# A graph kernel on TensorE: projecting a group three groups behind its sum instead of two

### Which function is being tuned?

```python
def _layernorm(x, axis=-1, eps=1e-05):
    m = jnp.mean(x, axis=axis, keepdims=True)
    v = jnp.var(x, axis=axis, keepdims=True)
    return (x - m) / jnp.sqrt(v + eps)

# x (100000, 128) f32; src, dst (50000,) i32; W (128, 128), b (128,), agg_weight (1,)
edge_index = jnp.stack([src, dst])
row, col = (edge_index[0], edge_index[1])
messages = jnp.einsum('ei,oi->eo', x[col], W) + b
out = jax.ops.segment_sum(messages * agg_weight, row, num_segments=x.shape[0])
x = _layernorm(x + out, axis=-1)
```

### What was edited?

TensorE's list interleaves `project` with a lag of three groups instead of two. Nothing else is changed.

```diff
@@ -752,7 +752,7 @@
                                                 skip_group_check=True)
                     last.then_inc(s_out, 1)
 
-                rounds([(aggregate, 0), (project, 2)])
+                rounds([(aggregate, 0), (project, 3)])
```

### What does the profiler show before the change?

One profiled execution on the slowest core, in us unless ns is written; L12 is line 12 of the kernel. 1 busy time (PEld: TensorE's weight loads), 2 busy tenths in 40 slices (PEclk: granted clock), 3 DMA queues, 4 the chain that ended last, 5 costly groups with the idle time before them and its releaser, 6 DMA issues.

```text
span 1002.6 us, 23002 instructions
## 1 busy us (share of the span) xinstructions
PE 802.3 (80%) x7923; PEld 572.9 (57%) x7925; DVE 753.4 (75%) x2446; ACT 646.1 (64%) x1603; POOL 536.4 (54%) x551
## 2 busy tenths in 40 slices
PE   5777688687878688888789779878888878888886
PEld 4634344444444466666657566666666666666665
DVE  8786567676766487787778678788778777878777
ACT  0355566666661367777767677767767766777768
POOL 2045445455445556665665656656566556566550
PEclk9878777878879799999999998999999999989989
DMA  2011112010001166666666575666666566566664
GB/s 66 23 28 39 45 43 55 23 33 25 23 19 44 42 182 193 197 212 193 192 190 201 183 223 175 193 204 190 197 198 204 183 207 191 181 197 216 181 199 161
DMA packets 79577, 139.15 MB, mean 139 GB/s; under 512 B 18344, under 2 KB 19380, under 8 KB 79462
## 3 DMA queue, kind: packets, MB, share of 16 engines
q1 hardware_dynamic: 62566, 110.59, 32.8%
q0 software_dynamic: 16896, 27.09, 12.2%
HBM read 85.64 MB, written 51.87 MB: 137 GB/s over the span
## 4 chain that ended last, share of the span: by engine, by line
PE 46%; DVE 15%; ACT 15%; issue 14%; another core or an unknown queue 10%; DMA 0%; SPq 0%; ACTq 0%; POOL 0%; DVEq 0%; POOLq 0%
PE bank L751 13%; PE bank L662 9%; ACT y L1125 8%; PE bank L725 4%; PE bank L721 4%; PE bank L723 4%; DVE stats L1007 3%; PE bank L735 3%; ACT aggT L1110 2%; PE bank L748 2%; ACT same_hi L1066 2%; DVE sel L991 2%; PE bank L577 2%; DVE rest L989 2%
## 5 line engine op out<-in xcount | busy, mean ns | idle before, releaser
L553 POOL DMA_INDIRECT xg<-in_x,table x411 | 407.8, 992 | 271.6 <-issue 103.5
L1125 ACT ACTIVATE y<-h,shift,rstd 128x128 f32<-128x128 f32 x778 | 319.4, 483 | 25.6 <-DVE shift L1018 12.3
L751 PE MATMUL bank<-wT,aggT 128*128 128x128 f32 x1568 | 241.5, 298 | 9.8 <-issue 9.6
L1000 DVE TENSOR_TENSOR h<-bank,xt 128x512 f32<-128x512 f32 x196 | 134.8, 688 | 147.9 <-remote 79.6
L751 PEld LDWEIGHTS bank<-wT,aggT 128*128 128x128 f32 x1568 | 201.3, 200 | 42.2 <-issue 29.7
L1110 ACT COPY aggT<-bank 128x512 f32<-128x512 f32 x196 | 112.5, 574 | 143.0 <-remote 110.5
L721 PE MATMUL bank<-sel,xg 128*128 128x397 bf16 (+52 forms) x720 | 189.6, 275 | 13.2 <-issue 12.8
L723 PE MATMUL bank<-sel,rest 128*128 128x397 bf16 (+52 forms) x720 | 195.7, 273 | 3.5 <-issue 3.3
L510 POOL DMA_INDIRECT place_scratch<-word_col,place_row x117 | 121.2, 1036 | 130.7 <-DVE place_row L888 85.1
L725 PE MATMUL bank<-sel,xl 128*128 128x397 bf16 (+52 forms) x720 | 186.4, 272 | 5.3 <-issue 5.0
L662 PE MATMUL bank<-oh_t,oh_s 128*128 128x411 bf16 x548 | 138.6, 414 | 12.1 <-issue 6.4
(11 more groups left out here) (145 smaller groups left out, 799.0 us busy)
## 6 DMA issues: line engine op xcount, KB each, us to landing
xt<-in_x SPq DMA_DIRECT2D x195, 256.0 KB
out<-y SPq DMA_DIRECT2D x195, 256.0 KB
xg<-in_x,table POOLq DMA_INDIRECT x411
hi_row<-hi_scratch SPq DMA_DIRECT2D x50, 128.0 KB
place_scratch<-word_col,place_row POOLq DMA_INDIRECT x117
place_scratch<-scattered SPq DMA_DIRECT2D x1, 411.0 KB, 3.5
scattered<-place_scratch SPq DMA_DIRECT2D x1, 411.0 KB, 2.9
oh_hiT<-ages SPq DMA_DIRECT2D x25, 4.0 KB
```

Of the source, the lines that this page charges most:

```text
L553: nc.gpsimd.indirect_dma_start(out=xg[:, XG_HOME[k]], out_offset=None, in_=x, in_offset=bass.IndirectOffsetOnAxis(ap=table[:, k, 0:1], axis=0)
L751: last = nc.tensor.matmul(OUT[u % RO][:, nodes[j]], aggT[:, u % RO, nodes[j]], wT[:], start=False, stop=True, skip_group_check=True)
L1000: V.tensor_tensor(h[:, u].rearrange("p j d -> p (j d)"), OUT[u % RO][:], xt[:, u].rearrange("p j d -> p (j d)"), ALU.add).then_inc(s_h, 1)
L1125: nc.scalar.activation(y[:, u, j], h[:, u, j], ACT.Identity, bias=shift[:, u, j:j + 1], scale=rstd[:, u, j:j + 1]).then_inc(s_y, 1)
```

### How long did it take before?

| | before |
|---|---|
| median of 3 runs (lowest to highest), us | 1002.35 (1001.08 to 1004.07) |
| profiled execution, us | 1004.35 |
| its span, us | 1002.6 |
| busy share of the span: PE / DVE / ACT / POOL | 80% / 75% / 64% / 54% |
| chain that ended last, by engine | PE 46%, DVE 15%, ACT 15%, issue 14%, another core or an unknown queue 10% |
| granted TensorE clock, mean of the core | 0.907 |

### Faster or slower?

The edit cost 2.6% of the run time.

| | before | after |
|---|---|---|
| median, same chip, 10 runs each, us | 1004.56 | 1033.28 |
| ratio, 95% interval | | 1.0262 (1.0228 to 1.0296) |
| profiled execution / its span, us | 1004.35 / 1002.6 | 1032.13 / 1030.4 |
| granted TensorE clock, mean | 0.907 | 0.903 |

What follows compares the result with a forecast made beforehand. The prediction took TensorE to set the pace in the group stage. It summed 1002 - 82 (old wait gone) + 60 (new wait) + 2 (end) to about 983 us, range 945 to 1030.

Steps and rivals of the forecast that it cites:

- the wait for the copies: TensorE ahead of L748, for copies of the odd group summed just earlier: 0.87 us a pair, predicted to go.
- the new wait: TensorE ahead of a sum, for ScalarE's copy held up by the late square root: 0.6 us a pair, 60 us.
- 5.3 us: Path from h over square root, normalisations and copy, with handing over, to TensorE's sum: 2.54, 1.84, about 0.6 and 0.3 us.
- TensorE's work in the two rounds between: TensorE's busy part, 83%, of two rounds of 3.40 us: 5.65 us, which the path would just fit.
- The guess that VectorE is 1 us late: VectorE, 78% busy, is often not free when the projection ends: an estimated 1 us of lateness.
- The normalisation was put at nothing: Four normalisations on ScalarE counted only within the square root's path, 1.84 us to their end; no separate wait priced.
- some 82 us would be won: The wait ahead of L748 over 98 pairs of the whole span, subtracted in full from the time.
- the end would cost 2 us: One more group after the last sum adds some 2 us.
- worst case: VectorE 1.5 us late on average, new wait 1.15 us a pair, 113 us, time about 1035 us; slower overall had 0.37.
- A small misreading: TensorE before L751, the multiplications by the weight: the prediction read no time lost there from 400 to 975 us.

### Why was the prediction wrong?

**Main cause, shown.** Projecting one group later made the kernel 2.6% slower because two distances in other engines' lists had been set for the earlier projection: TensorE's sums now waited for copies, and in the first groups for VectorE's matrices, that came late, and its idle time ahead of them rose from 13.2 to 125.3 us. With ScalarE's square root and normalisation one group further back, and VectorE's matrices one group further ahead, the changed kernel took 0.9998 of the time before (0.9966 to 1.0031). With the first edit alone it took 1.0123, with the second alone 1.0187. Without the change the two edits gave 0.9985, so they win nothing by themselves.

**That the wait for the copies would go: right.** TensorE's idle time ahead of the degree matmuls, which open the projection of each even group, fell from 81.5 to 2.9 us in the whole span.

**That the new wait would cost 60 us: wrong, and this is the step that failed.** The prediction let TensorE wait 0.6 us for each pair of groups, 60 us in all, because ScalarE's square root comes late and holds up the copy that a sum needs. Measured, TensorE's idle time ahead of the sums rose by 112 us, more than the 79 us of the wait that went. The mechanism was there, and most of what was priced was read well. From the addition of x of an odd group to the sum behind it the prediction had 5.3 us, and 80 odd groups (25 to 183) took 5.34 us on the mean. TensorE's work in the two rounds between was put at 5.65 us and took 5.61 us. The guess that VectorE is 1 us late was too low: from the end of a projection, as the profile models it, to the addition of x it was 2.1 us on the mean of the groups 25 to 184 (1.8 us before), though VectorE stood idle ahead of the addition for 141.4 us from 400 to 1000 us. But the priced wait, ahead of the sums of odd groups, was 27.0 us in that stretch, 0.31 us a pair. The larger part came from a stage that was not priced.

**The normalisation was put at nothing; it holds ScalarE just as well.** Ahead of the sums of even groups, whose copies stand behind the normalisation of an even group, TensorE waited 71.8 us in the same stretch, 0.84 us a pair. That normalisation needs a scale and a shift that VectorE makes behind the moments of the next even group. Counted in the engines' lists, the slack of both stages shrank alike: three sums stood between projecting a group and the sum that needs the copy behind the stage, and two stand there now. With the normalisation alone moved back the kernel took 1.0292 of the time before, with the square root alone 1.0256: nothing was won. ScalarE's idle time ahead of the two stages moved from one to the other (177.2 us with neither moved, 183.7 and 176.0 us with one); only with both moved did it fall, to 71.5 us. ScalarE does not pass a waiting instruction: in the timeline after, a copy whose sums had ended at 584.45 us ran only at 589.20 us, behind a normalisation ahead of which ScalarE had stood idle for 1.48 us. The Trainium skill's page "PSUM — Partial Sum Buffer", section "Engine vs sequencer instructions", states that the queues of ScalarE, VectorE and GpSimd are strictly first in, first out; the trace agrees for ScalarE, with these times.

**The start was missed altogether.** VectorE builds its matrices four groups ahead at first. With the projection three groups behind, the addition of x of a group and the matrices for the very next sum follow each other in one chain, 5.1 to 6.7 us a turn. The first twenty groups took 81.8 us instead of 69.5 us; with one more group of lead 70.6 us.

**That some 82 us would be won: not borne out either.** The idle time of one line was taken as time that the span would lose. In the kernel where both distances were mended, that wait was gone as well (4.5 us from 400 to 975 us, where it had been 73.2 us), and the time was that of before. Idle time ahead of the other matmuls rose from 21.8 to 81.3 us, nearly all with no releaser in the profile, and from 400 to 860 us TensorE was busy for 388.81 us instead of 380.26 us, at a granted clock of 0.92 instead of 0.94. With the same two edits and the old projection the wait shrank to 48.8 us, the idle time ahead of the others rose to 40.8 us, and the time stayed too. Why these gaps open and why the clock is lower was not tested and stays open.

**That the end would cost 2 us: wrong, it cost nothing** (17.6 us from the addition of x of group 190 to the end, in both profiles).

In sum the prediction had -82 + 60 + 2 us, which gives 982 us and not 983. On TensorE the two profiles have -79 us ahead of the degree matmuls and +112 us ahead of the sums, and the span grew by 27.8 us. It also had a worst case, VectorE 1.5 us late, 113 us of new waiting and 1035 us. That this lies within 2 us of the 1033.28 us measured is in part luck: its new wait was all behind the square root, and most of the measured one stood behind the normalisation and in the first groups. A small misreading did not matter: 8.4 us of idle time stood ahead of the multiplications by the weight before the change, not none.

### What carries over to other kernels?

A lag in one engine's list is half of a distance. Before moving it, count, for every stage on the other engines that depends on it, how many rounds lie between its producer and the next thing that its list delivers, and move those lags along. A wait that heads the list of idle times is not yet a gain: here 68.7 us of it went and the time stayed the same. Ask first what the engine would do instead. And where two stages of an engine that works in order are both late, moving one alone only moves the wait.

### What was not expected of the hardware?

In the changed kernel with both edits (ScalarE's two stages one group further back, VectorE's matrices one further ahead) TensorE stops among matmuls for which the profile shows no wait. Its timeline, 409 to 419.5 us: from 415.66 to 418.53 us four matmuls in a row, each of 0.2 to 0.3 us, start after gaps of 0.36 to 1.21 us, and the copy on ScalarE and the addition on VectorE start only as these gaps end (418.61, 418.86 us). By the ends that the profile models, the sums that the copy takes had ended at 413.25 us and the projection that the addition takes at 415.14 us. So either TensorE as a whole stood still, or it was behind the times that the profile gives it; which of the two is not shown. Loading of instructions does not explain most of these gaps: from 400 to 975 us they add up to 78.2 us, of which 28 us begin within 4 us of one of the 36 instruction packets of queue 8 (those shown do, the packet comes at 414.99 us), where chance would give some 22 us. With ScalarE's two stages alone moved it is 21 of 81.1 us.

```profile
413.08 0.17 PE L725 MATMUL bank<-sel,xl 128*128 128x14 bf16 x1
...
413.98 1.16 PE L751 MATMUL bank<-wT,aggT 128*128 128x128 f32 x8
...
415.66 0.22 PE L723 MATMUL bank<-sel,rest 128*128 128x138 bf16 x1 [0.36 <-issue]
...
417.09 0.22 PE L725 MATMUL bank<-sel,xl 128*128 128x138 bf16 x1 [1.21 <-issue]
...
417.82 0.32 PE L721 MATMUL bank<-sel,xg 128*128 128x383 bf16 x1 [0.51 <-issue]
418.53 0.34 PE L723 MATMUL bank<-sel,rest 128*128 128x383 bf16 x1 [0.39 <-issue]
418.61 0.59 ACT L1110 COPY aggT<-bank 128x512 f32<-128x512 f32 x1 [1.65 <-remote]
...
418.86 0.69 DVE L1000 TENSOR_TENSOR h<-bank,xt 128x512 f32<-128x512 f32 x1 [1.14 <-remote]
```

Also, the chain in the first groups went with a lower clock. From 320 to 378 us, where TensorE stood idle for 21.1 us ahead of its sums, the granted clock was 0.75 after, a mixture of its levels 1.2 and 2.4 GHz. It was 0.85 before, and 0.85 in the changed kernel with VectorE's matrices one group further ahead. TensorE was busy there for 36.89 us with 273 matmuls, and before for 41.71 us with 367. The row after:

```profile
320.00:378.00 58.00, 36.89 (x273) 25.98 (x270) 24.68 (x73) 17.91 (x40) 30.03 (x31) 0.75 0.26 73
```
